# Seams of a three-stage transformer kernel rearranged: weights loaded behind x, more warming, logits between down projections, weight products between transposes, last units added bank by bank

**Profile.** The page is one execution under the profiler, slowest core; times in us unless marked ns, Lnnn a source line. Parts: engine busy times, 40 slices in busy tenths (PEclk is TensorE's granted clock), DMA queues, the critical chain, the costliest instruction groups (busy, mean ns, idle before and its releaser), DMA issues.

```text
span 517.9 us, 8881 instructions
## 1 busy us (share of the span) xinstructions
PE 494.8 (96%) x2832; PEld 379.2 (73%) x2832; DVE 453.8 (88%) x964; ACT 243.3 (47%) x388; POOL 87.8 (17%) x80
## 2 busy tenths in 40 slices
PE   5999999998889999999999999999999999999996
PEld 4888999997566665656665666655588988999995
DVE  6579899999789989999999999999756689899987
ACT  3363444444657464656465565554401263444441
POOL 1144335381021000000000000000000034335310
PEclk9799999999899999999999999999999899999999
DMA  8922111000000000000000000000220002111002
GB/s 281 420 67 62 56 41 41 0 2 1 0 1 1 2 0 2 1 0 0 0 0 0 0 0 0 0 0 3 82 61 22 1 10 61 54 41 41 0 1 82
DMA packets 9097, 18.56 MB, mean 36 GB/s; under 512 B 1136, under 2 KB 3184, under 8 KB 8944
## 3 DMA queue, kind: packets, MB, share of 16 engines
q1 hardware_dynamic: 8064, 17.17, 10.0%
q10 hardware_dynamic: 1008, 1.07, 0.7%
HBM read 17.19 MB, written 1.05 MB: 35 GB/s over the span
## 4 chain that ended last, share of the span: by engine, by line
PE 57%; DVE 28%; issue 9%; ACT 3%; DVEq 2%; DMA 1%; SPq 0%; ACTq 0%
PE ps L238 15%; PE ps L240 14%; PE ps L239 14%; PE ps L656 5%; DVE psum_acc L1139 5%; PE ps L545 4%; DVE qu L1098 3%; DVE q_lo L1104 3%; DVE x L982 3%; DVE pr L1118 2%; PE ps L526 2%; PE ps L553 2%; DVE pr L1114 2%; DVE psum_acc L1136 1%; DVE m_lo L988 1%
## 5 line engine op out<-in xcount | busy, mean ns | idle before, releaser
L786 ACT ACTIVATE pr<-ps 128x1024 f32<-128x1024 f32 (+1 forms) x96 | 77.2, 812 | 94.7 <-PE ps L240 94.5
L982 DVE SCALAR_TENSOR_TENSOR x<-ps,g_now,x 128x256 f32<-128x256 f32 x256 | 106.0, 476 | 14.7 <-PE ps L240 14.5
L323 POOL TENSOR_TENSOR w_hi<-w_raw,ones 128x512 fp32r<-128x512 f32 x28 | 29.7, 1060 | 345.6 <-DVE g L972 269.4
L238 PE MATMUL ps<-w_hi,m_hi 128*128 128x256 f32 x288 | 83.1, 289 | 4.8 <-DVE m_lo L988 4.6
L239 PE MATMUL ps<-w_lo,m_hi 128*128 128x256 f32 x288 | 82.0, 285 | 0.0
L240 PE MATMUL ps<-w_hi,m_lo 128*128 128x256 f32 x288 | 82.0, 285 | 0.0
L709 ACT ACTIVATE mm<-ps 128x512 f32<-128x512 f32 x72 | 43.1, 598 | 66.1 <-PE ps L240 62.4
L545 PE MATMUL ps<-pr,vv 128*64 128x512 f32 (+3 forms) x384 | 73.0, 500 | 1.0 <-DVE pr L1114 0.7
L988 DVE TENSOR_TENSOR m_lo<-mm,m_hi 128x512 fp32r<-128x512 f32 x72 | 66.8, 929 | 8.1 <-ACT m_hi L715 7.2
L238 PE MATMUL ps<-q_hi,kk_hi 128*128 128x512 f32 (+1 forms) x192 | 70.5, 367 | 1.3 <-DVE q_lo L1104 0.6
L715 ACT CAST m_hi<-mm 128x512 fp32r<-128x512 f32 x72 | 44.7, 621 | 54.2 <-PE ps L240 53.9
(11 more groups left out here) (120 smaller groups left out, 747.5 us busy)
## 6 DMA issues: line engine op xcount, KB each, us to landing
w_raw<-in_ffn SPq DMA_DIRECT2D x34, 256.0 KB, 2.7
wo<-in_wo SPq DMA_DIRECT2D x1, 2048.0 KB, 14.1
out<-x SPq DMA_DIRECT2D x8, 128.0 KB, 1.8
x<-in_x ACTq DMA_DIRECT2D x4, 128.0 KB, 3.7
x<-in_x SPq DMA_DIRECT2D x4, 128.0 KB, 3.2
w_raw<-in_ffn ACTq DMA_DIRECT2D x2, 256.0 KB, 6.9
uq<-in_uq SPq DMA_DIRECT2D x1, 512.0 KB, 7.9
uk<-in_uk SPq DMA_DIRECT2D x1, 512.0 KB, 8.4
```

The lines of the kernel that those rows point to most:

```text
L238: nc.tensor.matmul(o, ah, bh, start=start, stop=False, skip_group_check=True)
L323: nc.gpsimd.tensor_tensor(w_hi[:, slot, :], w_raw[:, slot, :], ones[:, 0:1].to_broadcast([P, EW]), ALU.mult).then_inc(w_cut[f], 1)
L786: nc.scalar.activation(pr[:, s % NPB, :, 0:w], ps[s % 2][:, :, 0:w], ACT.Exp, scale=SCALE).then_inc(exp_done, 1)
L982: nc.vector.scalar_tensor_tensor(out=x[:, t, :], in0=unit_out(m, b), scalar=0.5 if j is None else g_now[:, t, j:j + 1], in1=x[:, t, :], op ...
```

**Starting point.**

| | before |
|---|---|
| median of 3 runs | 518.35 us |
| lowest, highest | 517.42, 520.01 us |
| the profiled execution, its own time | 519.7 us |
| its span in the profile | 517.9 us |
| TensorE matmul busy | 494.8 us (96%) |
| VectorE busy | 453.8 us (88%) |
| ScalarE busy | 243.3 us (47%) |
| GpSimd busy | 87.8 us (17%) |
| mean granted clock of TensorE | 0.986 |

**Reference program.**

```python
x = x + 0.5 * ffn(layernorm(x))        # 2 shared experts, 16 routed, top 2
x = x + attention(layernorm(x))        # 16 heads, latent keys and values, rotary part, causal
x = x + 0.5 * ffn(layernorm(x))

def ffn(x):
    shared = sum(gelu(x @ up_e) @ down_e for e in shared_experts)      # up 256x128, down 128x256
    gate = top2(softmax(x @ W_router))
    routed = sum(gate[:, e] * (gelu(x @ up_e) @ down_e) for e in routed_experts)
    return shared + routed

def attention(x):
    c_q, c_kv = x @ W_DQ.T, x @ W_DKV.T                                # 64 wide
    q = [c_q @ W_UQ.T, rope(c_q @ W_QR.T)]; k = [c_kv @ W_UK.T, rope(x @ W_KR.T)]; v = c_kv @ W_UV.T
    return softmax(causal(clip(q @ k.T, -80, 80)) / sqrt(192)) @ v @ W_O.T
```

**Change tried.** The copies of expert weights into SBUF wait for a late tile of x; the router's weights are fetched ahead of them. There are 21 warming matmuls at the start instead of 18, and 5 more behind the first transposes. In the expert layers the logits of two tiles stand ahead of the first down projection and two behind it, and the transposes of the second half stand together between the two down projections; each tile's logits wait for its own low part. The low part of the second expert layer's first unit is computed inside the normalisation's arithmetic. In the last three units of each expert layer VectorE adds the first two tiles when half the down projection is done. In attention, the products of uv and wo come between the transposes of tiles 0, 1 and tiles 2, 3, some copies of ScalarE and VectorE change places, and the last pair's first normalisation comes ahead of two sums.

```diff
+SPLIT = 2 * RING - 3
-WARM = 16
+FIRST_WARM = 21
@@ tr_ps(t, l): the bank of each transposed tile
             if l == 1:
-                return ps[0 if t >= HT else 3][:, t % 2, 0:D]
-            if t % HT < 2 or t == NT - 1:
-                return ps[3][:, t % HT % 3, 0:D]
-            return ps[1 if l == 0 or t >= HT else 2][:, 1 if t >= HT else t % 2, 0:D]
+                bank = 3 if t < HT else 1 if t < HT + 2 else 0
+            else:
+                bank = 3 if t % HT < 2 else 1 if t < HT and l == 0 else 2
+            return ps[bank][:, t % 2, 0:D]
@@ SyncE, and ScalarE's loads
                 sp.dma_start(x[:, t, :], x_in[t]).then_inc(x_in_s[t], 16)
+            sp.wait_ge(x_in_s[4], 16)
             load(0, 0, 0)
             load(0, 2, 2)
...
                 sc.dma_start(x[:, t, :], x_in[t]).then_inc(x_in_s[t], 16)
+            sc.dma_start(wr[:], router_in).then_inc(wr_loaded, 16)
+            sc.wait_ge(x_in_s[5], 16)
             for j in range(1, RING, 2):
                 sc.dma_start(w_raw[:, j, :], ffn_in[j:j + 1].rearrange("e p w -> p (e w)")
                              ).then_inc(w_loaded[0][j], 16)
-            sc.dma_start(wr[:], router_in).then_inc(wr_loaded, 16)
@@ TensorE: norm_T
                     pe.wait_ge(ln[l]["xn_ready"], t + 1)
-                    if t >= 2 and l == 1:
+                    if l == 1 and t in (2, 3):
                         pe.wait_ge(ln[1]["xlo_ready"], t - 1)
-                    elif t == NT - 1:
-                        pe.wait_ge(ln[l]["xlo_ready"], HT + 1)
+                    elif l == 1 and t == HT:
+                        pe.wait_ge(b_used, 2)
+                    elif l == 1 and t == HT + 2:
+                        pe.wait_ge(kr_ready, 1)
+                    elif t >= HT + 2:
+                        pe.wait_ge(fs[l // 2]["gelu_done"], t - HT - 1)
@@ TensorE: down and logits
+                        if split and b == 1:
+                            ins.then_inc(s["half_down"], 1)
                     ins.then_inc(s["down_done"], 1)
 
-                def logits(half):
-
-                    for t in range(half * HT, (half + 1) * HT):
+                def logits(t0, t1):
+
+                    for t in range(t0, t1):
+                        pe.wait_ge(ln[2 * f]["xlo_ready"], t + 1)
...
-                    ins.then_inc(s["logits_done"], 1)
+                        ins.then_inc(s["logits_done"], 1)
@@ TensorE: the start of an expert layer
                 if f == 1:
-                    pe.wait_ge(x_attn, NT)
-                if f == 0:
-                    norm_T(0, HT, NT - 1)
-                logits(0)
-                if f == 1:
-                    norm_T(2, HT, NT - 1)
+                    pe.wait_ge(x_attn, NT - 1)
+                logits(0, 2)
                 down(0, 0, FIRST[0][0])
-                norm_T(2 * f, NT - 1, NT)
+                logits(2, HT)
+                norm_T(2 * f, HT, NT)
                 down(1, 1, FIRST[1][0])
-                pe.wait_ge(ln[2 * f]["xlo_ready"], NT)
-                logits(1)
+                logits(HT, NT)
...
-                        down(n, m, (E_SH + order[m][0]) % RING)
+                        down(n, m, (E_SH + order[m][0]) % RING, last and m >= SPLIT)
@@ TensorE: the start of attention, and the start of the kernel
-                norm_T(1, 0, HT)
+                norm_T(1, 0, 2)
                 pe.wait_ge(fs[0]["x_done"], in_x(NU - 1))
                 make_b(0)
+                norm_T(1, 2, HT)
                 pe.wait_ge(fs[0]["x_done"], in_x(NU))
                 make_b(1)
                 pe.wait_ge(kvq_split, 1)
                 project(0)
-                pe.wait_ge(kr_ready, 1)
                 norm_T(1, HT, NT)
...
-            warm(WARM + 2, ps[0][:, 0, 0:P])
+            warm(FIRST_WARM, ps[0][:, 0, 0:P])
             norm_T(0, 0, HT)
+            warm(5, ps[0][:, 0, 0:P])
@@ ScalarE: the start of attention (normalise_attention takes a range of tiles)
                 take_b(0)
-                take_b(1)
-                sc.wait_ge(alo_ready, 2)
+                sc.wait_ge(alo_ready, 1)
                 sc.wait_ge(qr_split, 3)
                 stage(0, 0)
                 stage(1, 1)
-                normalise_attention(1)
+                take_b(1)
+                normalise_attention(1, HT, HT + 2)
                 queries_high(0)
+                normalise_attention(1, HT + 2, NT)
                 norm_hi(1, 1)
...
                 nope(0, 1, first_pair_ps[3])
+                sc.wait_ge(alo_ready, 2)
@@ VectorE: accumulate
+                    if split:
+                        ve.wait_ge(s["half_down"], m - SPLIT + 1)
+                    else:
+                        ve.wait_ge(s["down_done"], n + 1)
...
                     for b in range(HT):
+                        if split and b == 2:
+                            ve.wait_ge(s["down_done"], n + 1)
@@ VectorE: attention's start, its last pair, and the normalisation ahead of the second expert layer
                 a_low(0)
-                a_low(1)
                 statistics(1, range(HT, NT), ready)
                 shifts(1)
+                a_low(1)
...
+                    if s == NS - 1 and type(p) is int and p == NP - 1:
+                        normalise(p, 2 * p, 0)
                     if s >= 2:
                         add(p, s - 2)
...
                 pairs(ve, slot)
-                normalise(NP - 1, 2 * NP - 2, 0)
                 add(NP - 1, NS - 2)
...
-                statistics(2, range(HT, NT), lambda t: residual_attention(t) if t == NT - 1 else None)
+                statistics(2, range(HT, NT), lambda t: residual_attention(t) if t == NT - 1 else None,
+                           lambda: hidden_low(1, 0, 0))
```

More of the change, by code:

```diff
@@ L211, in build @@
             "logits_done", "lm_ready", "e_ready", "gates_ready", "g_now_ready",
-            "up_done", "gelu_done", "mhi_done", "mlo_done", "down_done",
+            "up_done", "gelu_done", "mhi_done", "mlo_done", "down_done", "half_down",
             "x_done"))
@@ L410, in up, with down @@
                     ins.then_inc(s["up_done"], 1)
-                def down(n, m, slot):
+                def down(n, m, slot, split=False):
                     shared = type(n) is int and n < 2 * E_SH
@@ L693, in norm_hi, with normalise_attention @@
                                    ).then_inc(ln[l]["xhi_ready"], 1)
-            def normalise_attention(half):
+            def normalise_attention(half, t0, t1):
                 sc.wait_ge(shift_ready, half + 1)
-                for t in range(half * HT, (half + 1) * HT):
+                for t in range(t0, t1):
                     if t >= HT:
@@ L795, in attention @@
                 nc.scalar.activation(table[:, 0:1], ident[:, 0:1], ACT.Exp).then_inc(table_used, 1)
-                normalise_attention(0)
+                normalise_attention(0, 0, HT)
                 a_high(0)
@@ L889, in statistics_of, with statistics, inverse_deviation @@
                     count(nc.vector.bn_stats(bst[:, t, :], x[:, t, :]))
-            def statistics(l, tiles, arrive):
+            def statistics(l, tiles, arrive, between=None):
                 statistics_of(tiles, arrive)
-                inverse_deviation(tiles)
-            def inverse_deviation(tiles):
+                inverse_deviation(tiles, between)
+            def inverse_deviation(tiles, between=None):
                 w = slice(tiles[0], tiles[-1] + 1)
@@ L907, in inverse_deviation @@
                                              ALU.add))
-                for _ in range(NEWTON):
+                for n in range(NEWTON):
+                    if n == 1 and between:
+                        between()
                     step(nc.vector.scalar_tensor_tensor(out=var, in0=r, scalar=-0.5, in1=r, op0=ALU.mult,
@@ L928, in norm_low, with hidden_low @@
                                             xT_hi[:, :, w].bitcast(F32), ALU.subtract).then_inc(ln[l]["xlo_ready"], 1)
+            def hidden_low(f, n, m):
+                ve.wait_ge(fs[f]["mhi_done"], n + 1)
+                nc.vector.tensor_tensor(m_lo[:, m % 2, :], mm[:, m % 2, :], m_hi[:, m % 2, :].bitcast(F32),
+                                        ALU.subtract).then_inc(fs[f]["mlo_done"], 1)
             def ffn(f, late):
@@ L945, in router_1 @@
                 def router_1():
-                    ve.wait_ge(s["logits_done"], 2)
+                    ve.wait_ge(s["logits_done"], NT)
                     L = LOGITS.rearrange("p (t a e) -> p t a e", a=2, e=E_RT)
@@ L973, in router_4, with accumulate @@
                                                    op1=ALU.mult).then_inc(s["gates_ready"], 1)
-                def accumulate(n, m, half, j=None):
-                    ve.wait_ge(s["down_done"], n + 1)
+                def accumulate(n, m, half, j=None, split=False):
+                    if split:
+                        ve.wait_ge(s["half_down"], m - SPLIT + 1)
+                    else:
```

(6 more changed lines are left out.)

**Forecast.** TensorE was taken to bound the kernel almost everywhere. Gains of 3.5 + 1 + 2 + 0.9 + 0.8 = 8.2 us, less 0.9, gave 7.3 us: from 518.35 to 511.0 us, range 507.0 to 515.2.

**Effect.** The kernel now needs 1.6% less time.

| | before | after |
|---|---|---|
| median | 518.4 us (4 runs, 517.42 to 520.01) | 510.08 us (4 runs, 509.73 to 510.83) |
| ratio, 95% interval | | 0.9838 (0.9811 to 0.9866) |
| profiled execution: its own time, span | 519.7, 517.9 us | 510.03, 508.2 us |
| TensorE matmul busy | 494.8 us | 492.8 us |
| mean granted clock of the profiled execution | 0.986 | 1.000 |

What follows compares the result with a forecast made beforehand.

Steps and rivals of the forecast that it cites:

- TensorE bounds the kernel and all gain lies in the seams: Whole kernel: TensorE's long loops stay untouched, so the gain comes from its idle gaps and the half-clock stretches after them.
- Half-clock stretches cost 5.7 us, of which 3.5 us return: Slow clock at 14 to 19, 132 to 135 and 408 to 412 us: 3.5 of 5.7 us credited as gain.
- Loading weights behind x shortens TensorE's wait of 3.0 us for xn by 1 us: At the start: expert weights follow x on the DMA engines, so the wait for xn shortens by about 1 us.
- an idle time of 0.60 us before the last statistics: At the start: the last statistics waited for x, which shared DMA engines with expert weights; basis for about 1 us.
- The third part: Second expert layer's start, 408 to 412 us: granted clock 0.57, costing about 1.7 us.
- Waits on xT_lo, 3.7 us, give 2 us: Two waits of transposes, 3.7 us: about 2 us gained, as VectorE and ScalarE limit the same seam.
- The wait of 0.9 us ahead of the output projection: Before the output projection: the 0.9 us wait disappears, since the normalisation runs ahead of the sum.
- Bank-by-bank additions, 0.8 us for both tails: Last units of both expert blocks: perhaps 0.6 us from each tail, counted as 0.8 us together because VectorE is nearly full.
- Less 0.9 us for what moves elsewhere: Whole kernel: 0.9 us deducted from the summed gain of 8.2 us, leaving 7.3 us.
- The other side, weights that arrive too late: Start: weights arrive 3 us or more later, first up projection late, reordered seams open new waits; 520 us; slower 0.04.

**Why the prediction was right, and where single terms missed.**

The 8.3 us have two causes of about equal size: TensorE's clock, which no longer falls to half at the seams between the stages, and waits at the same seams and in the tail that moved work now fills or shortens. With dummy matmuls alone at the three seams, and nothing moved, the kernel before went from 518.93 to 514.75 us: 4.2 us of granted clock, with an interval of 2.1 to 5.0. The rest, about 4 us, is work that was moved. Its parts are read from two traces that both keep the full clock, the one with dummy matmuls alone and the one of the whole change, 4.8 us apart: weight products in a wait between transposes (1.9 us), the last pair's normalisation ahead of its sums (0.9), the down projection ahead of most of the logits (0.6), the last additions bank by bank (0.9), and 0.5 us at the load of x. About the same split shows without any edit. Of 35 further executions of the kernel before, 15 had a mean granted clock of 0.986 and a median span of 517.8 us; three had 1.000 and spans of 512.3 to 512.7 us, 5.2 us less with the same program. The change has 508.2 us, another 4.1 to 4.5 less.

Step by step:

- **TensorE bounds the kernel and all gain lies in the seams.** Right. Between the seams the two traces differ by 0.02 us over the first expert layer and 0.01 us over the output projections.
- **Half-clock stretches cost 5.7 us, of which 3.5 us return.** The mechanism was right and the size too small, since the change leaves all three stretches at 1.00 in its trace. The warming alone, put into the kernel before, brought 2.25 us up to the first logits. Nine dummy calls in attention's wait of 2.2 us brought 1.39 us up to the first scores, with the uv and wo products at 3.67 us instead of 4.99. At the second expert layer, 11.01 us with dummy work stand against 12.54 without. Together that is 5.2 us, against the kernel before at its slowest clock; by the medians it was 4.2. The third part is not certain in any one execution: that stretch ran at 1.00, in 11.03 us, in one trace in which nothing had been done to it.
- **Loading weights behind x shortens TensorE's wait of 3.0 us for xn by 1 us.** This is the step that failed. The wait fell to 1.2 us, but 1.5 of these 1.8 us are warming matmuls that last longer. With the expert weights no longer held back behind x in the changed kernel, xn began at 10.26 us against 10.25. Over the other kept traces xn began at 10.07 to 10.25 us with the new loads and at 10.33 to 10.77 with the old, so perhaps 0.4 us belong to the new order of loads with the router's weights first; no run settles that. The prediction took an idle time of 0.60 us before the last statistics as a sign that the weights delayed x; with the weights out of the way the last tiles' statistics waited 1.01 us, and they ended at 7.30 us instead of 7.55.
- **Waits on xT_lo, 3.7 us, give 2 us.** Right in direction and near in size: the seam into attention gained 3.25 us, and without its 1.39 us of clock 1.9 us are left. With the products put back behind all four transposes the kernel took 512.72 us. One of its executions kept the full clock and took 510.80 us, which would leave only 0.7 us for the bare wait. So the wait is worth 0.7 to 1.9 us, and a single execution doesn't settle where between.
- **The wait of 0.9 us ahead of the output projection.** Right: the stretch from the first attention scores to the output projection is 0.90 us shorter, and the wait is in all four traces with the old order and in none of the four with the new. This part had no run of its own.
- **Bank-by-bank additions, 0.8 us for both tails.** The sum was right and its halves were not. With the additions put back to whole down projections the last stretch took 103.45 us against 102.62, so they bring 0.83 us there, and nothing at the first layer's end. At that end TensorE's wait of 1.2 us for m_lo is in both traces, with layernorm statistics between VectorE's additions.
- **Less 0.9 us for what moves elsewhere.** Nothing moved elsewhere: the long stretches between the seams are equal within 0.02 us. That the sum came so near, 511.0 us forecast and 510.08 measured, owes something to luck. This deduction and the cautious 3.5 us for the clock made the sum too small, and the 1 us for x made it too large.
- **The other side, weights that arrive too late.** It did not come up. ScalarE had its three weight copies done at 10.48 us, ahead of the first transposes it takes at 11.20 us.

The Trainium skill, TensorE: Matmul & The Clock Gate, section "What's actually happening", says that the clock has two levels, set by how busy the array has recently been, and that the number of slow matmuls differs from run to run of one kernel. The traces agree with both: 0.50 and 1.00 are the levels the matmuls show, and one unchanged kernel had mean clocks from 0.986 to 1.000 in 35 executions, worth 5.2 us.

**What to carry to other kernels.**

Read the granted clock of each seam beside TensorE's idle time: here a wait of 2.2 us between attention's first transposes cost 0.7 to 1.9 us by itself, and at least 1.4 us more in the half-speed matmuls behind it. The cheapest test of such a seam is a handful of dummy matmuls in the wait itself, on a free PSUM bank; if that alone gives time, the clock is the cause, and useful work moved into the wait can give both. An idle time that names a DMA is no measure of what an earlier DMA would bring; look at when the last consumer starts with and without it.

**What the hardware showed that was not expected.**

The clock did not fall behind a short gap in every execution of the same program. The second expert layer's start ran at 0.57 from 408 to 412 us in the trace of the kernel before, and at 1.00 from 404 to 412 us in the kernel before with nine dummy matmuls in attention's wait, which has the same code there. In the change with its weight products put back behind all four transposes, three executions had a mean clock of 0.997 and took 512.41 to 513.06 us, and one had 1.000 and took 510.80 us. Filling the gaps took away most of the spread: the twelve executions with dummy matmuls at all three seams lie between 513.87 and 515.47 us and the four of the change within 1.1 us, those of the kernel before between 514.0 and 521.4 us. One of the change's four still had a mean clock of 0.997. How the chip came to choose in one execution or the other was not tried.
